# Narrow attentions: block-wise keys by four DMAs from one copy, instead of four masked copies on ScalarE

**Profile.** The page is one execution under the profiler, slowest core; times in us unless marked ns, Lnnn a source line. Parts: engine busy times, 40 slices in busy tenths (PEclk is TensorE's granted clock), DMA queues, the critical chain, the costliest instruction groups (busy, mean ns, idle before and its releaser), DMA issues.

```text
span 439.0 us, 8834 instructions; the slowest of 8 cores (435.1 to 439.0 us)
## 1 busy us (share of the span) xinstructions
PE 379.3 (86%) x3329; PEld 305.2 (70%) x3329; DVE 314.5 (72%) x744; ACT 228.4 (52%) x379; POOL 198.1 (45%) x242
## 2 busy tenths in 40 slices
PE   2869877989999998979999997967988999997784
PEld 1445565669798986869999997834655777664464
DVE  2589936767886887783667774598999889652885
ACT  3359752553544655362222233256888988774431
POOL 3176793332312545330144423275676656641442
PEclk9999987998999999998999999996999999966998
DMA  6600000000170000030048730000000000000001
GB/s 96 210 0 2 2 0 1 1 8 1 51 247 1 0 2 2 1 64 1 1 93 96 88 98 0 1 1 1 9 7 10 9 2 1 1 2 0 1 12 39
DMA packets 13206, 12.83 MB, mean 29 GB/s; under 512 B 4219, under 2 KB 11563, under 8 KB 12780
## 3 DMA queue, kind: packets, MB, share of 16 engines
q1 hardware_dynamic: 13164, 12.26, 13.3%
HBM read 9.64 MB, written 2.62 MB: 28 GB/s over the span
## 4 chain that ended last, share of the span: by engine, by line
PE 60%; DVE 17%; issue 9%; ACT 7%; POOL 4%; DMA 2%; SPq 1%; POOLq 0%; DVEq 0%; ACTq 0%
PE banks L425 7%; PE banks L1361 6%; PE banks L414 4%; PE banks L441 4%; PE banks L1346 3%; PE banks L1347 3%; PE banks L1348 3%; PE banks L1039 3%; PE banks L1075 3%; PE banks L1050 3%; PE banks L1017 2%; PE banks L1064 2%; DVE narrow_b_row_max L560 2%; DVE narrow_b_scores L554 2%; PE banks L1770 2%
## 5 line engine op out<-in xcount | busy, mean ns | idle before, releaser
L348 POOL TENSOR_TENSOR narrow_b_scores<-narrow_b_scores,narrow_b_row_max 128x1024 f32<-128x1024 f32 (+1 forms) x32 | 49.7, 1562 | 22.7 <-DVE narrow_b_row_max L560 22.7
L1406 ACT ACTIVATE moe_gate<-banks 128x512 f32<-128x512 f32 x32 | 19.1, 597 | 62.0 <-PE banks L1348 62.0
L965 POOL TENSOR_TENSOR cross_probs<-cross_exps,cross_inv_sums 128x616 f32<-128x616 f32 x16 | 19.5, 1219 | 62.9 <-DVE cross_inv_sums L1232 62.9
L425 PE MATMUL banks<-ident,narrow_b_scores 128*128 128x128 f32 (+1 forms) x256 | 37.3, 292 | 5.1 <-ACT narrow_b_scores L478 4.2
L1472 DVE TENSOR_TENSOR moe_hidden<-moe_gate,banks 128x512 f32<-128x512 f32 x32 | 22.0, 686 | 25.8 <-ACT moe_gate L1406 25.7
L425 PEld LDWEIGHTS banks<-ident,narrow_b_scores 128*128 128x128 f32 (+1 forms) x256 | 30.0, 152 | 14.7 <-ACT narrow_b_scores L478 8.2
L348 POOL TENSOR_TENSOR narrow_a_scores<-narrow_a_scores,narrow_a_row_max 128x1024 f32<-128x1024 f32 x16 | 30.7, 1930 | 20.6 <-DVE narrow_a_row_max L560 20.6
L484 ACT COPY narrow_b_probsT<-banks 128x1024 f32<-128x1024 f32 (+1 forms) x32 | 32.4, 1013 | 12.9 <-PE banks L425 12.6
L1361 PE MATMUL banks<-moe_wd,moe_hidden 128*128 128x128 f32 x256 | 34.3, 277 | 0.8 <-DVE moe_hidden L1472 0.5
L1361 PEld LDWEIGHTS banks<-moe_wd,moe_hidden 128*128 128x128 f32 x256 | 31.2, 191 | 1.6 <-issue 0.8
L478 ACT ACTIVATE narrow_b_scores<-narrow_b_scores 128x1024 f32<-128x1024 f32 (+1 forms) x32 | 28.7, 898 | 5.1 <-POOL narrow_b_scores L348 5.0
(11 more groups left out here) (278 smaller groups left out, 1135.7 us busy)
## 6 DMA issues: line engine op xcount, KB each, us to landing
bias_lines<-self_line SPq DMA_DIRECT2D x1, 2048.0 KB, 24.1
moe_gate_raw<-in_moe_gate SPq DMA_DIRECT2D x1, 1024.0 KB, 6.2
moe_up_raw<-in_moe_up SPq DMA_DIRECT2D x1, 1024.0 KB, 10.3
moe_wd<-in_moe_down SPq DMA_DIRECT2D x1, 1024.0 KB, 11.9
self_bias<-bias_lines SPq DMA_DIRECT2D x1, 1024.0 KB, 6.0
x_all<-in_x SPq DMA_DIRECT2D x4, 128.0 KB, 5.7
self_w<-in_self_w SPq DMA_DIRECT2D x2, 256.0 KB, 3.1
cross_w_raw<-in_cross_wq SPq DMA_DIRECT2D x1, 512.0 KB, 8.2
```

The source lines that it names most:

```text
L348: pool.tensor_tensor(scores, scores, self.buf.row_max[:, chunk, :].unsqueeze(2).to_broadcast([TOK, 8, self.KL]), ALU.subtract).then_inc(se ...
L425: last = pe.transpose(self.banks_probsT[0:self.KL, h * TOK:(h + 1) * TOK], self.buf.scores[:, chunk, h, 0:self.KL], self.core.ident[:, :])
L965: pool.tensor_tensor(self.probs[:, r % 2, :, :], self.exps[:, r % 2, :, :], self.inv_sums[:, r % 2, :].unsqueeze(2).to_broadcast([TOK, 8, ...
L1406: act.activation(self.gate[:, e % 2, :, :], self.bank_gate[e % 2].rearrange("p (f t) -> p f t", f=self.F_TILES), ACT.Silu).then_inc(self.g ...
```

**Timings so far.**

| what | value |
|---|---|
| time, median of 3 runs | 443.52 us (442.55 to 443.59) |
| time of the profiled execution | 440.83 us |
| its span, slowest core (all cores) | 439.0 us (435.1 to 439.0) |
| busy: PE, DVE, ACT, POOL | 379.3, 314.5, 228.4, 198.1 us (86%, 72%, 52%, 45%) |
| chain that ended last, by engine | PE 60%, DVE 17%, issue 9%, ACT 7%, POOL 4%, DMA 2% |
| masked key copies (L502), 48 of them | medians 574, 576 and 489 ns in the three attentions |
| granted clock, core 0 | 0.955 |

**Task.**

```python
x = x + attn0(ln(x))                 # narrow, causal
x = x + cross0(ln(x), ctx)           # wide, 16 heads of 64
x = x + mixture(ln(x))               # 8 experts
x = x + attn1(ln(x))                 # narrow, relative bias
x = x + cross1(ln(x), ctx)           # narrow, 77 context tokens
x = x + gated_columns(ln(x))
# a narrow attention, H = 16, D = 8
q, k, v = (t.reshape(B, T, H, D) for t in split(x @ W_qkv + b_qkv))
att = einsum('bqhd,bkhd->bhqk', q, k) * D ** -0.5 + bias_or_mask
out = einsum('bhqk,bkhd->bqhd', softmax(att), v).reshape(B, T, C) @ W_proj + b_proj
```

**Patch.** ScalarE copies the keys once, unmasked, into a tile `k`. SyncE then issues four DMAs within SBUF, each of which takes every fourth row of `k` (32 rows, one head of each group of four) to its slot of `k_wide`. The zeros in the other rows are set once for each of the two sets of buffers by GpSimd. For that the channels of q and k are dealt anew on the host: within a group of 32, head j has rows j, j+4, j+8 and so on. The scores wait for the four DMAs. The constant `head_rows`, its load and the product `k_bias` are gone.

```diff
-EARLY = 16 * 4
+EARLY = 16 * 3
@@ load_constants
-        sync.dma_start(self.head_rows[:, :], head_rows).then_inc(self.early_loaded, 16)
@@ NarrowBuffers
-        self.k_wide = sb("k_wide", [128, 2, 2, QUADS, TOK], span=(4 * phase, last - 1))
+        self.k_wide = sb("k_wide", [128, 2, 2, QUADS, TOK], span=(first, last - 1))
+        self.k = sb("k", [128, 2, 2, TOK], span=(4 * phase, last - 1))
@@ NarrowAttention
+    def zero_keys(self, eng, parity):
+        eng.memset(self.buf.k_wide[:, parity, :, :, :], 0.0).then_inc(self.s.zeroed[parity], 1)
+
+    def spread_keys(self, sync, p):
+        n = self.base + p
+        wait_for(sync, self.s.qk_ready, n + 1)
+        sync.wait_ge(self.s.zeroed[p % 2], self.buffer_set)
+        wait_for(sync, self.s.score_psum, (n - 1) * 4)
+        for j in range(QUADS):
+            rows = slice(j, 128, QUADS)
+            sync.dma_start(self.buf.k_wide[rows, p % 2, :, j, 0:self.KP],
+                           self.buf.k[rows, p % 2, :, 0:self.KP]).then_inc(self.s.k_spread[p % 2], 16)
@@ multiply_scores
             wait_for(pe, self.s.qk_ready, self.base + p + 1)
+            wait_for(pe, self.s.k_spread[p % 2], ((self.base + p) // 2 + 1) * 16 * QUADS)
@@ copy_qk
+        wait_for(act, self.s.k_spread[p % 2], n // 2 * 16 * QUADS)
         act.activation(self.buf.q[:, p % 2, :], self.bank_front[:, 0:256], ACT.Identity, bias=self.cols[:, 0:1])
         keys = self.bank_front[:, 256:256 + 2 * self.KP].rearrange("p (u k) -> p u k", u=2)
-        for j in range(QUADS):
-            last = act.activation(self.buf.k_wide[:, p % 2, :, j, 0:self.KP], keys, ACT.Identity,
-                                  bias=self.k_bias[:, j:j + 1], scale=self.core.head_rows[:, j:j + 1])
-        last.then_inc(self.s.qk_ready, 1)
+        act.activation(self.buf.k[:, p % 2, :, 0:self.KP], keys, ACT.Identity, bias=self.cols[:, 1:2]).then_inc(
+            self.s.qk_ready, 1)
@@ NarrowChain.sync
+        if r == 1 and front:
+            front.spread_keys(sync, front_pair)
@@ gpsimd, at the start and again in step 10
+            self0.zero_keys(pool, 0)
+            self0.zero_keys(pool, 1)
@@ lay_out
+    source = rows // 32 * 32 + rows % QUADS * HD + rows % 32 // QUADS
+    def deal(w, cols):
+        w[:, 0:2], cols[:, 0:2] = w[:, 0:2, source], cols[source, 0:2]
```

More of the change, by code:

```diff
@@ L82, in __init__ @@
         self.ident_bf = self.sbuf("ident_bf", [128, 128], BF16)
-        self.head_rows = self.sbuf("head_rows", [128, QUADS])
         slots = PHASES * PAIRS
@@ L141, in normalise, with load_constants @@
         return last
-    def load_constants(self, sync, identity, head_rows):
+    def load_constants(self, sync, identity):
         sync.dma_start(self.ident[:, :], identity).then_inc(self.early_loaded, 16)
-        sync.dma_start(self.head_rows[:, :], head_rows).then_inc(self.early_loaded, 16)
     def load_pair(self, sync, x, pair):
@@ L177, in __init__ @@
         self.ones_ready = core.sem("narrow_ones_ready")
+        self.zeroed = [core.sem(f"narrow_zeroed{n}") for n in range(2)]
+        self.k_spread = [core.sem(f"narrow_k_spread{n}") for n in range(2)]
 class NarrowBuffers:
@@ L195, in __init__ @@
         self.row_max = sb("row_max", [TOK, 4, 8])
-        self.scores = sb("scores", [TOK, 4, 8, TOK])
+        self.scores = sb("scores", [TOK, 4, 8, TOK], span=(4 * phase, last))
         self.probsT = sb("probsT", [TOK, 2, 8 * TOK])
@@ L236, in __init__ @@
         self.w, self.cols, self.b_out = sb("w", [C, 4, C]), sb("cols", [C, 3]), sb("b_out", [TOK, C])
-        self.k_bias = sb("k_bias", [C, QUADS])
         setup = (min(4 * phase - 4, 9), max(0, 4 * phase))
@@ L298, in set_ones @@
         eng.memset(odd[:, :, :, :, 16 + PVW:32], 0.0).then_inc(self.s.ones_ready, 1)
+    def zero_keys(self, eng, parity):
+        eng.memset(self.buf.k_wide[:, parity, :, :, :], 0.0).then_inc(self.s.zeroed[parity], 1)
     def scale_weights(self, dve):
         dve.wait_ge(self.weights_loaded, EARLY if self.base == 0 else 16 * self.loads)
-        dve.tensor_tensor(self.k_bias[:, :], self.core.head_rows[:, :], self.cols[:, 1:2].to_broadcast([C, QUADS]), ALU.mult)
         last = dve.tensor_copy(self.bv_wide[:, :], self.cols[:, 2:3].to_broadcast([C, TOK]))
@@ L2153, in _ @@
                     core.load_pair(sync, d["x"], 0)
-                    core.load_constants(sync, d["identity"], d["head_rows"])
+                    core.load_constants(sync, d["identity"])
                     self0.load_weights(sync)
@@ L2195, in _ @@
                         self1.set_ones(pool)
+                        self1.zero_keys(pool, 0)
+                        self1.zero_keys(pool, 1)
                     if (step, r) == (11, 0):
@@ L2285, in layout_constants @@
         onehot[bucket_of(n - (TOK - 1)), (n - (TOK - 1)) % (2 * TOK)] = 1.0
-    head_rows = (np.arange(C)[:, None] // HD % QUADS == np.arange(QUADS)[None, :]).astype(np.float32)
-    return {"identity": identity, "head_rows": head_rows, "causal": causal, "onehot": onehot}
+    return {"identity": identity, "causal": causal, "onehot": onehot}
 def lay_out(i):
@@ L2293, in stack @@
         return np.stack(matrices, axis=1)
+    rows = np.arange(C)
+    source = rows // 32 * 32 + rows % QUADS * HD + rows % 32 // QUADS
+    def deal(w, cols):
+        w[:, 0:2], cols[:, 0:2] = w[:, 0:2, source], cols[source, 0:2]
     a = {name: np.asarray(value) for name, value in i.items()}
@@ L2334, in lay_out @@
     arrays.update(layout_constants())
+    for name in ("self0", "self1", "cross1"):
+        arrays[name + "_w"], arrays[name + "_cols"] = np.array(arrays[name + "_w"]), np.array(arrays[name + "_cols"])
+        deal(arrays[name + "_w"], arrays[name + "_cols"])
     return {name: np.ascontiguousarray(value) for name, value in arrays.items()}
```

**Predicted.** TensorE was taken to bound most of the kernel (86% busy, 60% of the chain of waits). The sum was 443.5 + 6.5 - 2.9 - 1.3 = about 446 us, predicted as 446.0 us, range 440.5 to 450.0.

**After the run.** New time over old: 1.0052, so slower.

The changed kernel takes 444.37 us (median) where the kernel before takes 443.19 us beside it. The ratio is 1.0052, with a 95% interval of 1.0033 to 1.0071: 1.5 to 3.1 us slower. Ratios here are of the means of fast runs (two runs of the changed kernel, 458.15 and 481.55 us, with half the cores at a lower clock, are left out), and so this one is larger than that of the two medians. The profiled execution took 444.43 us, with a span of 442.5 us on the slowest core (438.6 to 442.5 over all cores).

A forecast was written before the change was run, and what follows sets the result against it.

The forecast's parts named there:

- The first pair's keys land at about 21.4 us: First pair at the start: keys land at about 21.4 us behind the weights, costing 6.5 us, nearly all lasting.
- The keys' way through DMAs is hidden in the steady state: Later pairs: four issues (about 1.5 us) and a 2.0 us landing fit in 7 us before the second pair's scores.
- 1.45 us come back at each of two pairs: Key copies on the chain at 36.89 and 269.30 us: dropping three of four saves 1.45 us for each pair.
- 1.45 us at the fifth pair: Key copies on the chain at 269.30 us: dropping three of four saves 1.45 us.
- Another 1.3 us from exponentials and probability copies that come earlier: Exponentials and probability copies reach TensorE earlier: estimated 1 to 2 us saved, with 1.3 us in the sum.
- The clearing of the wide keys falls into idle time: Clearing of the wide keys on GpSimd: falls into idle time, with no cost in the sum.
- The rival: First spread skips the weights' queue, landing at about 17 us: 2.3 us lost, 4 to 5 regained, 441.5 us; faster 0.25.

**Why the prediction came out as it did, and which of its steps failed.**

**The main cause** of the slowdown is the first pair of the first attention. The four DMAs that spread its keys stand behind seven loads of the wide attention's constants, first on SyncE and then in the DMA queue, so that its scores start at 21.79 us instead of 14.79. That pair alone on DMAs took 448.91 us, 6.05 us more than the kernel before. All pairs but that one on DMAs took 437.48 us, 5.4 us less. With the seven loads issued behind the first spread (and VectorE's first use of them one step later), the scores started at 14.89 us and the kernel took 439.41 us.

- *The first pair's keys land at about 21.4 us, 6.5 us late, behind the weights, and nearly all of it lasts to the end.* Right: they landed at 21.66 us; the same VectorE instructions of the two kernels are 6.5 us apart at 20 us and still 6.3 us at 262 us (means of the eight cores; by core 3.9 to 7.7 at 262 us), and that pair alone on DMAs cost 6.05 us. The forecast landing was met by two errors that cancel: it left out the issues ahead of the fourth DMA, 2.1 us, and that DMA landed after 5.95 us and not 7.7. The Trainium skill, "DMA: Bandwidth & Descriptors", section "Queues, rings and completion order", says that each DMA engine takes its descriptors in the order of the ring. The trace agrees: the same transfer lands 1.8 us after issue with an empty queue (median) and 4.2 to 6.0 us after it behind the weights. It is no strict order of landing: three of the four land before the load that was issued just ahead of them, at 12.80 us, and lands 8.2 us later.
- *The keys' way through DMAs is hidden in the steady state.* Right in effect: ten pairs on DMAs, without the first and the fifth, took 442.97 us against 442.68. The size was off: four issues take 2.6 us (0.6 us each) and not 1.5.
- *1.45 us come back at each of two pairs whose copies stand on the chain, at 36.89 and 269.30 us.* The first of the two, the third pair, failed. On core 0 the copies held ScalarE until 38.72 us, but its next work was a copy of transposed probabilities, and TensorE finished those transposes at 38.64 us. Timeline before:

```profile
36.41 0.48 ACT L499 ACTIVATE narrow_a_q<-banks,self_cols 128x256 f32<-128x256 f32 x1
...
36.78 1.94 ACT L502 ACTIVATE narrow_a_k_wide<-banks,self_k_bias,head_rows 128x256 f32<-128x256 f32 x4
...
37.55 1.09 PE L425 MATMUL banks<-ident,narrow_a_scores 128*128 128x128 f32 x8
...
38.68 1.01 ACT L484 COPY narrow_a_probsT<-banks 128x1024 f32<-128x1024 f32 x1
```

  In the changed kernel ScalarE is free early and waits for TensorE. Timeline after:

```profile
43.27 0.48 ACT L516 ACTIVATE narrow_a_q<-banks,self_cols 128x256 f32<-128x256 f32 x1
...
43.64 0.48 ACT L518 ACTIVATE narrow_a_k<-banks,self_cols 128x256 f32<-128x256 f32 x1
...
44.41 1.09 PE L441 MATMUL banks<-ident,narrow_a_scores 128*128 128x128 f32 x8
...
45.54 1.01 ACT L500 COPY narrow_a_probsT<-banks 128x1024 f32<-128x1024 f32 x1 [1.43 <-PE banks L441]
```

  From the copy of q to the copy of the probabilities it takes 2.27 us before and 2.27 us after, and so on every core: nothing was won there.
- *1.45 us at the fifth pair* (the first of the fourth block). The place was right: TensorE's wait for the keys is 1.46 us shorter there in the trace, as forecast. As a term of the sum it was too small: the fifth pair alone on DMAs made the kernel 3.35 us faster (2.8 to 4.4). Of this 2.25 us are seen between 262 and 273 us: 1.45 from the wait, 0.8 in the mean of the cores from a clock that stays at full on the four of them where it fell in the profile of the kernel before. About 1.1 us lies behind 387 us, where the clock differs from profile to profile, and stays open.
- *Another 1.3 us from exponentials and probability copies that come earlier.* This failed: with ten pairs, all but the first and the fifth, on DMAs, ScalarE is busy 12.9 us less and the kernel takes 442.97 us against 442.68, between 0.8 us faster and 1.1 us slower. The prediction drew this term from no row, and its estimate was 1 to 2 us.
- *The clearing of the wide keys falls into idle time.* Right: with no pair on DMAs, and the clearing, the dealt channels and the places of the tiles as in the change, the ratio is 0.9999.

The forecast sum was 6.5 - 2.9 - 1.3 = 2.3 us, and the measured loss is 1.5 to 3.1 us. That it fits so well is partly luck: the amount taken off (4.2 us) was near the measured 3.35, but it was booked on three places and came from one. The two effects measured alone multiply to 1.0144 x 0.9919 = 1.0062, within the interval of the change. The rival, that transfers within SBUF do not queue behind the weights and land 2 us after the last issue, did not happen: the last landed 5.95 us after its issue.

**What to carry to other kernels.**

When work moves from an engine to DMAs, price the first use by what stands ahead of it on the issuing engine and in the queue, not by the landing of the steady state: the same four DMAs took 11 us from the key copy to the scores behind the loads and 4.2 us ahead of them, and a change of order turned a loss of 0.5% into a gain of 0.8%. A piece on the chain of waits is worth its length only if nothing else ends beside it; look at when the other inputs of its successor are ready. Work taken from an engine off the chain of waits may be worth nothing: 12.9 us less on ScalarE over ten pairs did not move the time here.

**What the runs showed of the hardware that was not expected.**

- An issue of a 32 KB transfer within SBUF over 32 partitions held SyncE for 0.60 us (median), where the kernel's first loads over 128 partitions took 0.43 to 0.47 us each.
- In the changed kernel the issue of one 512 KB load held SyncE for 3.61 us, where the issues of the two loads of that size just ahead took 0.47 and 0.43 us. Issued behind the four spreads, the same load held it for 0.43 us.
- One wait of 2.9 us on TensorE was followed, on four of the eight cores of the kernel before, by a granted clock of 0.65 to 0.92 over windows of 4 us (a mean of full clock and half), and on the other four by none. The cores that met it lost 1.6 us more than the cores that did not. Over the four kernels with this wait it was 11 of 32 cores, not the same ones each time, and over the four with a wait of 1.42 us none of 32.
